# Part of a three-term recurrence moved from VectorE to ScalarE in the bracketing of eigenvalues

## The edit

For the steps t that `ahead(t)` names (3 to 9, and then four of every six: those with t mod 6 = 0, 1, 2, 3), ScalarE forms `e(t) * row(t-2)` in a buffer of four (slices of `under`, which is otherwise used after the counting). VectorE waits for it and makes the second instruction of the step a plain addition, `row(t) = e2p + w`, in the place of the multiply and add. These are 171 steps of a pass. The other steps, in which p2 is a scaled row, are as before. So that ScalarE knows that an odd row is there, the drain at the end of each odd step now signals `odd_made`, as that of the even steps signals `pair_made`.

```diff
+        e2p = [under[:, 12 + i, :] for i in range(4)]
+        odd_made, e2p_ready = sem("odd_made"), sem("e2p_ready")
...
+        def ahead(t):
+
+            return 3 <= t <= HALF and not (t > 2 * GROUP - 3 and t % GROUP in (4, 5))
+
+        AHEAD = sum(ahead(t) for t in range(1, HALF + 1))
+
+        def ahead_to(t):
+            return sum(ahead(u) for u in range(1, t + 1))
...
         @block.scalar
         def _(act):
-            def run(base):
+            def run(base, odd):
                 for c in range(PAIRS + 1):
                     if c < PAIRS:
                         r = 2 * c % RING
+                        if ahead(2 * c + 3):
+                            act.wait_ge(odd_made, odd + c + 1)
+                            act.activation(e2p[(2 * c + 3) % 4], row(2 * c + 1), ACT.Identity,
+                                           scale=em[:, 2 * c + 3:2 * c + 4]).then_inc(e2p_ready, 1)
                         act.wait_ge(pair_made, base + c + 1)
+                        if ahead(2 * c + 4):
+                            act.activation(e2p[(2 * c + 4) % 4], row(2 * c + 2), ACT.Identity,
+                                           scale=em[:, 2 * c + 4:2 * c + 5]).then_inc(e2p_ready, 1)
                         act.activation(sgn[:, c % 8, :, :], ring[:, r:r + 2, :], ACT.Sign).then_inc(signed, 1)
...
-            run(0)
+            run(0, 0)
             with act.Fori(0, FINE) as rd:
-                run(rd * PAIRS + PAIRS)
+                run(rd * PAIRS + PAIRS, rd * PAIRS + PAIRS)
...
-            def run(base, ebase):
+            def run(base, ebase, abase):
...
-                    stt(row(t)[lanes, :], p2[lanes, :], em[lanes, t:t + 1], w[lanes, :], ALU.mult, ALU.add)
+                    if ahead(t):
+                        v.wait_ge(e2p_ready, abase + ahead_to(t))
+                        tt(row(t)[lanes, :], e2p[t % 4][lanes, :], w[lanes, :], ALU.add)
+                    else:
+                        stt(row(t)[lanes, :], p2[lanes, :], em[lanes, t:t + 1], w[lanes, :], ALU.mult, ALU.add)
...
                     if t % 2 == 0:
                         d().then_inc(pair_made, 1)
-                    elif not made:
-                        d()
+                    else:
+                        d().then_inc(odd_made, 1)
...
-            run(0, 0)
+            run(0, 0, 0)
...
-                run(rd * PAIRS + PAIRS, rd * (LOW + 1) + LOW + 1)
+                run(rd * PAIRS + PAIRS, rd * (LOW + 1) + LOW + 1, rd * AHEAD + AHEAD)
```

## The program it belongs to

```
x, adj -> ... eigenvectors of a symmetric 512x512 matrix -> graph and feed-forward layers -> (16, 512, 128)
```

```
p(t) = (x - d(t)) * p(t-1) + e(t) * p(t-2)        for t = 1 .. 256, from both ends of the matrix
e(t) = -(off-diagonal)^2, the number of sign changes = number of eigenvalues below x
```

## Where the time went without the edit

| what | value |
|---|---|
| median of 3 runs | 12770.2 us (12768.63 to 12771.18) |
| profiled execution: its own time, span | 12774.61 us, 12772.8 us |
| VectorE busy over the span | 7779.6 us, 61% |
| ScalarE busy over the span | 3423.6 us, 27% |
| 6700 to 7000 us (in the bracketing): VectorE busy, ScalarE busy, TensorE busy | 242.32, 99.36, 128.96 of 300.00 us |
| granted TensorE clock from 6700 to 7000 us | 0.50 |

### Profiler output for the unedited kernel

The page is one execution under the profiler, slowest core; times in us unless marked ns, Lnnn a source line. Parts: engine busy times, 40 slices in busy tenths (PEclk is TensorE's granted clock), DMA queues, the critical chain, the costliest instruction groups (busy, mean ns, idle before and its releaser), DMA issues. The chain is left out here.

```text
span 12772.8 us, 137965 instructions
## 1 busy us (share of the span) xinstructions
PE 7571.0 (59%) x28050; PEld 5080.5 (40%) x28056; DVE 7779.6 (61%) x33515; ACT 3423.6 (27%) x11308; POOL 514.6 (4%) x757
## 2 busy tenths in 40 slices
PE   6776777766655795910444444201357854787779
PEld 5666666666555563300222222101235433333332
DVE  6666666665666888886888888778643544322211
ACT  2222222232222554600333333100002323410033
POOL 0000000000000342300000000000000000000000
PEclk5555555555555897955555555555677876899978
DMA  0000000000000000000000000000000000000000
GB/s 20 1 1 0 1 0 0 1 1 1 1 1 1 15 1 1 0 0 15 1 1 1 1 1 1 1 0 0 0 14 3 1 4 0 4 4 0 0 3 13
DMA packets 38271, 35.49 MB, mean 3 GB/s; under 512 B 10138, under 2 KB 29928, under 8 KB 37355
## 3 DMA queue, kind: packets, MB, share of 16 engines
q1 hardware_dynamic: 37616, 29.02, 0.8%
HBM read 20.53 MB, written 8.48 MB: 2 GB/s over the span
## 5 line engine op out<-in xcount | busy, mean ns | idle before, releaser
L754 PE MATMUL banks<-st_sgn,st_add 128*128 128x384 bf16 x768 | 367.4, 478 | 1087.8 <-ACT st_sgn L792 1087.8
L268 PE MATMUL banks<-tri_pair_p,ones 128*128 128x1 f32 x1022 | 299.5, 362 | 1199.3 <-DVEq L434 1146.9
L792 ACT ACTIVATE st_sgn<-st_ring 128x384 bf16<-128x384 f32 x768 | 401.3, 523 | 1468.7 <-DVEq L948 1468.7
L415 DVE CUSTOM_DVE_ANT_0 tri_work<-banks,tri_row 128x512 f32<-128x512 f32 (+3 forms) x1279 | 654.3, 553 | 217.2 <-PE banks L211 141.6
L268 PEld LDWEIGHTS banks<-tri_pair_p,ones 128*128 128x128 f32 x1022 | 256.0, 311 | 1281.1 <-DVEq L434 1198.8
L241 PE MATMUL banks<-ident,tri_cur_hot 128*128 128x128 f32 x2558 | 722.5, 449 | 0.0
L2168 PE MATMUL banks<-ident,ZR 128*128 128x128 f32 x96 | 21.6, 418 | 1148.7 <-PEq L1195 671.9
L910 DVE SCALAR_TENSOR_TENSOR st_w<-st_x,st_d,st_ring 128x192 f32<-128x192 f32 (+1 forms) x1278 | 534.7, 418 | 179.8 <-issue 121.0
L754 PEld LDWEIGHTS banks<-st_sgn,st_add 128*128 128x128 bf16 x768 | 80.3, 105 | 1367.0 <-issue 1367.0
L241 PEld LDWEIGHTS banks<-ident,tri_cur_hot 128*128 128x128 f32 x2558 | 606.1, 333 | 0.0
L262 PEld LDWEIGHTS banks<-tri_ZU,tri_cur_hot 128*128 128x128 f32 x2398 | 568.9, 333 | 0.0
(11 more groups left out here) (1023 smaller groups left out, 19817.6 us busy)
## 6 DMA issues: line engine op xcount, KB each, us to landing
x<-X SPq DMA_DIRECT2D x1, 4096.0 KB, 15.9
out<-X SPq DMA_DIRECT2D x1, 4096.0 KB, 15.9
tri_adj_rows<-in_adj SPq DMA_DIRECT2D x1, 1024.0 KB, 5.5
tri_adj_cols<-in_adjT SPq DMA_DIRECT2D x1, 1024.0 KB, 7.7
U<-in_adjT SPq DMA_DIRECT2D x1, 1024.0 KB
UT<-in_l0g_WihT SPq DMA_DIRECT2D x1, 1024.0 KB
ZTP<-in_l0g_WhhT SPq DMA_DIRECT2D x1, 1024.0 KB
l2g_mask<-in_adj SPq DMA_DIRECT2D x1, 1024.0 KB, 5.1
```

Of the source, the lines that this page charges most:

```text
L268: pe.matmul(P_sum, C.ones[:, :], pair_p[:, :], start=True, stop=True).then_inc(p_summed, 1)
L415: v.tensor_tensor_reduce(work[:, b, c:N], PA[:, b, c:N], row[:, c:N], 1.0, 0.0, ALU.mult, ALU.add, q4[:, b:b + 1])
L754: pe.matmul(sums(c), add[:, EACH, :], flat(sgn[:, c % 8, :, :]), start=True, stop=False, skip_group_check=True)
L792: act.activation(sgn[:, c % 8, :, :], ring[:, r:r + 2, :], ACT.Sign).then_inc(signed, 1)
```

## Measured

The kernel needs nearly the same time, 0.28% more.

The changed kernel takes 12810.85 us in the median of 9 runs (12788.38 to 12818.13), the kernel before 12770.27 us beside it. The ratio is 1.0028 with a 95% interval of 1.0017 to 1.0038: slower by about 36 to 41 us. The profiled execution has a span of 12808.9 us, 36.1 us more than before.

A forecast was written before the change was run, and what follows sets the result against it. The prediction took VectorE's chain of dependent instructions to bound the bracketing. Signals (+34 us) and waits (+60 us) less the cheaper additions (-68 us) made +26 us, so 12796 us, range 12742 to 12835 us.

The forecast's parts named there:

- VectorE's chain sets the pace, so each distance between its instructions counts one for one: In the bracketing, ScalarE idles 1048.1 of 1500 us waiting for VectorE, so VectorE's instructions, drains and waits move the end directly.
- The addition saves 0.066 us in 1026 steps, 68 us: In VectorE's converted steps, a plain two-operand instruction takes 352 ns against 418 for the multiply and add: -68 us.
- Each odd step's drain that signals costs 0.04 to 0.05 us more than a plain one: At the end of VectorE's odd steps, signalling drains add 0.04 to 0.05 us in 768 steps: +34 us.
- A wait in the loop costs 0.07 us: In VectorE's 855 looped converted steps, the added wait against a register's value costs 0.07 us each: +60 us.
- ScalarE does not hold VectorE up: In the bracketing, ScalarE's two added products fit in a pair's time of about two microseconds on average; no time added.
- The other side: In VectorE's converted steps, the wait's register arithmetic runs during the first instruction and costs nothing: 12736 us; faster by over 0.2%: 0.17.

## Afterwards

### Why the prediction was right

The main cause of the slowdown is the register instruction that VectorE executes ahead of each wait against a value computed from the loop's register. There are 170 of them in each of the five looped passes, and they cost 0.07 us each, 12 us a pass or 61 us in all. Put into the kernel before, each with a wait that was reached long before and nothing else changed, they lengthened a looped pass from 349.8 to 362.0 us and the kernel from 12774.2 to 12831.63 us. Taken out of the changed kernel together with the wait, they left 12747.63 us, faster than the 12775.5 us of the kernel before beside it.

Point by point:

- *VectorE's chain sets the pace, so each distance between its instructions counts one for one.* Right. What the parts do to a looped pass, each read apart from the others, adds up: +5.5 us for the signals put into the kernel before alone (355.3 against 349.8 us), +12.2 us for the register instructions put into it alone (362.0), -10.3 us for 171 additions that are 0.060 us shorter, and +0.8 us for a longer wait for TensorE, told below. The sum of +8.2 us is near the measured +8.5 us (358.3 against 349.8). It cannot close better than to about 1 us: a pass also holds four to seven isolated gaps of 0.35 us, at the same steps in all passes of a run and at other steps when the program is another; what makes them was not tried. Five passes make +42 us, and the written-out pass, where the value is a constant, gained 3.9 us.
- *The addition saves 0.066 us in 1026 steps, 68 us.* Over-sized, and this is where most of the difference between the forecast +26 us and the measured +38 to 41 us lies. The row had come from another two-operand instruction, of 352 ns. The addition here takes 358 ns, which makes 0.060 us, and the distance behind it falls by as much (0.61 to 0.55 us): 61 us in 1026 steps. Of this about 55 us are left, as a looped pass with signals and additions but without the waits is only 9.1 us shorter than with the signals alone (346.2 against 355.3 us); most of the rest is the longer wait for TensorE.
- *Each odd step's drain that signals costs 0.04 to 0.05 us more than a plain one.* Right: the signals alone, with nobody waiting for them, made 12799.4 us (12775.5 us for the kernel before beside it) and a looped pass 5.5 us longer, which is 0.043 us each and 33 us in 768. The Trainium skill, page "VectorE: DVE Perf Modes", section "The DRAIN you can't avoid", says of eight copies with a semaphore after each that the semaphore costs nothing extra. That is said of signals on copies; here the signal is on a drain written as an instruction of its own, and the trace has 0.54 us behind a signalling one against 0.49 us behind a plain one. The measurement decides.
- *A wait in the loop costs 0.07 us.* Right in size (0.071), but the name was too broad. A reached wait is free: 171 of them a pass against a constant made 12774.64 us, and against a register's value, which was already there for all but a dozen, 12770.3 us, where the kernel before took 12775.5 us beside them; both ratios have 1 within their intervals. What costs is the instruction that forms a new value, and the program adds it only where no earlier wait has left that value.
- *ScalarE does not hold VectorE up.* Right for the products themselves. With the wait put on something always reached, and the products formed but not waited for, a looped pass stays at 358.3 us. The list of waits names ScalarE's products for some of VectorE's idle time (changed kernel, 6400 to 8100 us; columns: line, releaser, us in total, times, longest), but as the time is the same without waiting for them, that idle time is the distance that the register instruction makes:

```profile
DVE st_ring L951 <- ACT st_under L804: 13.5, 54, 0.5
...
DVE st_ring L951 <- ACT st_under L808: 1.6, 8, 0.2
```

  What the prediction did not have is a detour over TensorE, which a few times in a pass exchanges values between partitions, and VectorE waits for that. This wait grew by 4.8 us over the six passes, 0.8 us a pass. Before (5900 to 8100 us):

```profile
DVE st_en L892 <- PE banks L735: 23.9, 18, 2.4
```

  and in the changed kernel:

```profile
DVE st_en L910 <- PE banks L746: 28.7, 22, 2.4
```

  It is 28.5 us as well with the products formed and no wait for them, and 23.3 us with the signals alone. That TensorE's exchange starts later because a product now stands ahead of the signs in ScalarE's queue (product at 6801.21, signs at 6801.57 us) is argued, not shown.

- *The other side: the register arithmetic is hidden behind the first instruction of the step.* It is not: 0.56 us from the first instruction to the second with it, 0.49 us without. In the program it stands behind the drain that waits for the first instruction, and in the trace it starts 0.03 us after that drain's end and takes 0.04 us. Whether it would be hidden in front of that drain was not tried.

### What to carry to other kernels

In a chain of short dependent instructions on one engine, what counts is the distance from start to start (0.49 us here), and not the instruction's own 0.42 us. What a cheaper instruction saves (0.06 us) has to be weighed against each signal (0.043 us) and each register instruction (0.07 us) that it brings. Before work is handed to another engine inside a hardware loop, count the newly formed wait values in the instruction list: waits against constants, or against a value that an earlier wait has formed, were free here. Total busy time is no guide: VectorE's fell by 70.7 us and the kernel became slower.

### What was not expected of the hardware

A reached wait is free even against a register (12770.3 us with 171 added waits a pass), so that the whole price of "a wait in a loop" is one register instruction of 0.07 us. The kernel before pays it too: its wait for the ring at each odd step has such an instruction, and the way from an even step to the next is 0.61 us in the loop where it is 0.54 us in the written-out pass, where the same wait is against a constant:

```profile
6199.59 0.42 DVE L931 SCALAR_TENSOR_TENSOR st_ring<-st_ring,st_e,st_w 128x192 f32<-128x192 f32 x1
...
6200.13 0.42 DVE L910 SCALAR_TENSOR_TENSOR st_w<-st_x,st_d,st_ring 128x192 f32<-128x192 f32 x1
```
